# Attention over 16 images: GpSimd's wavelet work and row scatter in smaller pieces, two images per group loaded inside SBUF, another order of steps

## The diff under test

- GpSimd's rebuild is cut into 10 pieces instead of 5 and runs from one turn into the next (`tokr`); its analysis has 6 pieces instead of 5, from remainder 3 into remainder 0 (`toka`). Each piece has its own place in STEPS.
- VectorE's weighted sums of a group, before spread over the turns of remainder 0 and 1, are 10 pieces, all in the turn of remainder 1.
- The four row scatters of an image (`rows`, one step) become `rsc_0` to `rsc_3`, four steps across two turns.
- The first two images of every group are copied from `rec` into `x` inside SBUF, as before only those of group 0; the store to DRAM holds only the other two images. `x_landed` gives the count of the semaphore.
- The order of all steps in the list is new; `q` is one place earlier (n2, not f), the `p1` start at the head of a turn.

The diff, cut to its core:

```diff
@@ -328,20 +328,26 @@
-        STEPS = [("weights", "o"),
-                 ("p2_0", "t"), ("p1_7", "t"), ("av_3", "p"), ("shift_1", "t"), ("q", "f"), ("rk", "o"), ("tsum", "n2"), ("rows", "o"),
-                 ("p2_1", "t"), ("tsm", "n2"), ("ot_1", "p"), ("texp", "n2"), ("p1_0", "n"), ("sw_1", "t"), ("tgate", "n2"),
-                 ("p2_2", "t"), ("av_0", "t"), ("qlo", "f"), ("stq", "f"), ("p1_1", "n"), ("tprd_0", "n2"), ("k", "f"), ("otv_1", "p"), ("p1_2", "n"),
-                 ("aT", "p"), ("klo", "f"), ("tprd_1", "n2"),
-                 ("p2_3", "t"), ("p1_3", "n"), ("tprd_2", "n2"), ("out", "p"), ("tok_0", "n2"), ("shift_0", "n"), ("tok_1", "n2"),
-                 ("p2_4", "t"), ("res", "p"), ("av_1", "t"), ("ld", "n2"), ("p1_4", "n"), ("sw_0", "n"), ("nrm", "p"), ("stk", "f"),
-                 ("p2_5", "t"), ("v", "n"),
-                 ("p2_6", "t"), ("tok_2", "n2"), ("tok_3", "n2"), ("p1_5", "n"), ("ot_0", "t"), ("otv_0", "t"), ("hT", "p"), ("av_2", "t"),
-                 ("tokin", "n2"), ("tprd_3", "n2"), ("tprd_4", "n2"),
-                 ("p2_7", "t"), ("p1_6", "n"), ("tprd_5", "n2"), ("xT", "n2"), ("tok_4", "n2"), ("xb", "n2"), ("lg", "p"), ("tprd_6", "n2"),
-                 ("route", "p")]
+        STEPS = [("weights", "o"), ("p1_0", "n"),
+                 ("p2_0", "t"), ("ld", "n2"), ("tsum", "n2"), ("tsm", "n2"), ("qlo", "f"), ("av_3", "p"), ("sw_1", "t"), ("tokr_7", "f"),
+                 ("p1_1", "n"),
+                 ("p2_1", "t"), ("ot_1", "p"), ("stq", "f"), ("k", "f"), ("otv_1", "p"), ("texp", "n2"), ("tprd_0", "f"), ("tokr_8", "f"),
+                 ("toka_3", "f"), ("p1_2", "n"), ("tgate", "n2"),
+                 ("p2_2", "t"), ("aT", "p"), ("av_0", "t"), ("klo", "f"), ("tokr_0", "n2"), ("p1_3", "n"), ("tokr_1", "n2"),
+                 ("p2_3", "t"), ("toka_4", "f"), ("tprd_1", "f"), ("out", "p"), ("tprd_2", "f"), ("v", "n"), ("shift_0", "n"), ("stk", "f"),
+                 ("p2_4", "t"), ("res", "p"), ("tprd_3", "f"), ("tokr_2", "n2"), ("xT", "n2"), ("rsc_1", "o"), ("p1_4", "n"), ("tokr_3", "n2"),
+                 ("tprd_4", "f"), ("tokr_4", "n2"), ("sw_0", "n"), ("nrm", "p"), ("tprd_5", "f"), ("tokr_9", "f"), ("tprd_6", "f"), ("av_1", "t"),
+                 ("recout", "n2"),
+                 ("p2_5", "t"), ("p1_5", "n"), ("ot_0", "t"), ("otv_0", "t"), ("xb", "n2"), ("hT", "p"),
+                 ("p2_6", "t"), ("tprd_7", "f"), ("tprd_8", "f"), ("tokr_5", "n2"), ("p1_6", "n"), ("lg", "p"), ("tokr_6", "n2"), ("route", "p"),
+                 ("toka_0", "n2"),
+                 ("p2_7", "t"), ("p1_7", "n"), ("tprd_9", "f"), ("toka_1", "n2"), ("av_2", "t"), ("rk", "p"), ("rsc_2", "o"), ("shift_1", "n"),
+                 ("rows", "p"), ("rsc_3", "o"), ("rsc_0", "p"), ("toka_2", "n2"), ("toka_5", "f"), ("imgin", "n2"), ("q", "n2")]
 
         AHEAD = {"n2": 0, "f": -1, "n": -2, "t": -3, "p": -4, "o": -5}
+
+        def x_landed(i):
+            return 48 * (i // IPG) + (32 if i % IPG < 2 else 48)
...
             def rec_out(g):
                 sp.wait_ge(q["rec_ok"], 2 + g)
-                first = 2 * 32 if g == 0 else 0
-                sp.dma_start(rec_v[g][first:P], rec[first:P].rearrange("p r w -> p (r w)")).then_inc(q["rec_out"], 16)
+                sp.dma_start(rec_v[g][P // 2:P], rec[P // 2:P].rearrange("p r w -> p (r w)")).then_inc(q["rec_out"], 16)
 
             def direct(i):
                 for t in range(TPI):
-                    at = 32 * i + 16 * t
-                    sp.dma_start(x[i][:, t, :], rec[at:at + 16]).then_inc(x_in[i], 16)
+                    at = 32 * (i % IPG) + 16 * t
+                    sp.dma_start(x[i % 2][:, t, :], rec[at:at + 16]).then_inc(x_in[i % 2], 16)
...
-            def tokin(i):
+            def imgin(i):
                 if i % IPG == 1 and i // IPG + 2 < GROUPS:
                     image_in(i // IPG + 2)
+
+            def recout(i):
                 if i % IPG == 3 and i // IPG + 1 < GROUPS:
                     rec_out(i // IPG + 1)
...
-                sp.wait_ge(q["rec_out"], 16 * (i // IPG + 1))
-                sp.dma_start(x[i % 2][:], h0_v[i]).then_inc(x_in[i % 2], 16)
+                if i % IPG < 2:
+                    sp.wait_ge(q["rec_ok"], 2 + i // IPG)
+                    direct(i)
+                else:
+                    sp.wait_ge(q["rec_out"], 16 * (i // IPG + 1))
+                    sp.dma_start(x[i % 2][:], h0_v[i]).then_inc(x_in[i % 2], 16)
...
-            def columns(l):
-                lo, hi, _, _ = halves(l)
+            def columns_lo(l):
                 pair = (image if l == 1 else low[l - 1])[:].rearrange("p r (w two) -> p r w two", two=2)
-                c.run(nc.gpsimd.tensor_tensor(lo, pair[:, :, :, 0], pair[:, :, :, 1], ALU.add))
-                c.run(nc.gpsimd.tensor_tensor(hi, pair[:, :, :, 0], pair[:, :, :, 1], ALU.subtract))
+                c.run(nc.gpsimd.tensor_tensor(halves(l)[0], pair[:, :, :, 0], pair[:, :, :, 1], ALU.add))
+
+            def columns_hi(l):
+                pair = (image if l == 1 else low[l - 1])[:].rearrange("p r (w two) -> p r w two", two=2)
+                c.run(nc.gpsimd.tensor_tensor(halves(l)[1], pair[:, :, :, 0], pair[:, :, :, 1], ALU.subtract))
...
             def analyse(g, piece):
                 if piece == 0:
                     pool.wait_ge(q["img_in"], 16 * (g + 1))
                     pool.wait_ge(q["rec_ok"], g + 1)
-                    columns(1)
+                    columns_lo(1)
                 if piece == 1:
+                    columns_hi(1)
+                if piece == 2:
                     made()
                     rows_lo(1)
-                if piece == 2:
+                if piece == 3:
                     rows_hi(1)
-                if piece > 2:
-                    l = piece - 1
+                if piece > 3:
+                    l = piece - 2
                     made()
-                    columns(l)
+                    columns_lo(l)
+                    columns_hi(l)
                     made()
                     rows_lo(l)
                     rows_hi(l)
-                if piece == 4:
+                if piece == 5:
                     made()
                     pool.sem_inc(q["ana_ok"], 1)
...
+            def columns_back(l, side):
                 lo, hi, _, _ = halves(l)
                 dst = (back[l - 1] if l > 1 else rec)[:].rearrange("p r (w two) -> p r w two", two=2)
-                c.run(nc.gpsimd.tensor_tensor(dst[:, :, :, 0], lo, hi, ALU.add))
-                c.run(nc.gpsimd.tensor_tensor(dst[:, :, :, 1], lo, hi, ALU.subtract))
+                c.run(nc.gpsimd.tensor_tensor(dst[:, :, :, side], lo, hi, (ALU.add, ALU.subtract)[side]))
 
             def rebuild(g, piece):
                 if piece == 0:
                     pool.wait_ge(q["gate_ok"], g + 1)
+                    c.run(nc.gpsimd.tensor_scalar(back[3][:], low[3][:], gate[:, 0:1], None, ALU.mult))
+                    all_scaled(3)
+                    made()
+                    rows_back_lo(3)
+                    rows_back_hi(3)
+                if piece == 1:
+                    made()
+                    columns_back(3, 0)
+                    columns_back(3, 1)
+                    all_scaled(2)
+                if piece == 2:
+                    made()
+                    rows_back_lo(2)
+                    rows_back_hi(2)
+                    made()
+                    columns_back(2, 0)
+                    columns_back(2, 1)
+                if 3 <= piece < 6:
+                    scaled(1, piece - 3)
+                if piece == 6:
+                    made()
+                    rows_back_lo(1)
+                if piece == 7:
+                    rows_back_hi(1)
+                if piece == 8:
+                    made()
                     pool.wait_ge(q["rec_out"], 16 * g)
-                    if g == 1:
-                        for u in range(2):
-                            pool.wait_ge(x_in[u], 32)
-                    c.run(nc.gpsimd.tensor_scalar(back[3][:], low[3][:], gate[:, 0:1], None, ALU.mult))
-                if piece < 2:
-                    l = 3 - piece
-                    all_scaled(l)
-                    rows_back(l)
-                    columns_back(l)
-                if piece == 2:
-                    all_scaled(1)
-                if piece == 3:
-                    rows_back(1)
-                if piece == 4:
-                    columns_back(1)
+                    for u in range(2):
+                        pool.wait_ge(x_in[u], x_landed(IPG * (g - 1) + u))
+                    columns_back(1, 0)
+                if piece == 9:
+                    columns_back(1, 1)
                     made()
                     pool.sem_inc(q["rec_ok"], 1)
...
-            def tok(i, piece):
+            def toka(i, piece):
                 if i % IPG == 3 and i // IPG + 2 < GROUPS:
                     analyse(i // IPG + 2, piece)
+
+            def tokr(i, piece):
```

(96 more changed lines are left out.)

## What the kernel has to compute

```python
h = _L0_tok_ref(x, ...)        # per image: 3-level Haar analysis, gates by weighted sums, rebuild
    for _ in range(3):
        cur, h, v, d = _dwt2(cur); details.append((h, v, d))
    aw = sigmoid(cur.reshape(B, -1) @ Wa + ba); rec = cur * aw
    for (h, v, d), (Wd, bd) in zip(reversed(details), det_params):
        w = softmax(stack([h, v, d]).reshape(B, -1) @ Wd + bd)
        rec = _idwt2(rec, h * w[:, 0], v * w[:, 1], d * w[:, 2])
h = _layernorm(h + _L0_attn_ref(h, ...))   # 16 images of 256 tokens x 256, 16 heads of 16
    scores = einsum('bhqd,bhkd->bhqk', Q, K) * scale
    out = einsum('bhqk,bhkd->bhqd', softmax(scores), V) @ Wo.T + bo
h = _layernorm(h + _L0_ffn_ref(h, ...))    # 8 experts, top 2: the attention part scatters rows to them
h = _layernorm(h + _L1_attn_ref(h, ...))
h = _layernorm(h + _L1_ffn_ref(h, ...))
```

## Baseline

| what | value |
|---|---|
| median of 3 runs | 1462.86 us |
| the profiled execution: its time | 1469.06 us |
| its span | 1467.1 us |
| busy: PE, DVE, ACT, POOL | 1262.5, 956.9, 528.6, 712.7 us |
| PE busy, window 240 to 280 us (a group's wavelet work beside attention) | 36.93 of 40 us, clock 0.96 |
| DVE busy, the same window | 37.99 of 40 us |
| one rebuild on POOL with a row root between (187.70 to 213.14 us) | 25.4 us |
| one analysis on POOL with a row root between (220.99 to 236.10 us) | 15.1 us |
| waits 60 to 460 us: `top_a` (DVE) for PE L704 | 51.2 us, 49 times |

### Profiler output for the unedited kernel

One profiled execution on the slowest core, in us unless ns is written; L12 is line 12 of the kernel. 1 busy time (PEld: TensorE's weight loads), 2 busy tenths in 40 slices (PEclk: granted clock), 3 DMA queues, 4 the chain that ended last, 5 costly groups with the idle time before them and its releaser, 6 DMA issues. The chain is left out here.

```text
span 1467.1 us, 23655 instructions
## 1 busy us (share of the span) xinstructions
PE 1262.5 (86%) x6856; PEld 891.6 (61%) x6856; DVE 956.9 (65%) x2759; ACT 528.6 (36%) x999; POOL 712.7 (49%) x912
## 2 busy tenths in 40 slices
PE   1358989989999759999999658899995899999997
PEld 0245656656666436666666447777774567667675
DVE  6657989988887455555555578999985444444443
ACT  1025545546565412222222266666652111111111
POOL 6664286282222244445555246666663454544543
PEclk9869989989999769999999868887887899999999
DMA  6266646546874513211211242321000821101000
GB/s 175 49 103 111 116 79 133 84 84 141 168 149 108 200 47 107 72 63 62 65 60 53 80 143 94 103 90 48 22 16 30 295 98 32 33 29 32 27 18 12
DMA packets 88714, 125.79 MB, mean 86 GB/s; under 512 B 17728, under 2 KB 71630, under 8 KB 87632
## 3 DMA queue, kind: packets, MB, share of 16 engines
q1 hardware_dynamic: 68800, 84.61, 25.2%
q0 software_dynamic: 16416, 38.46, 8.4%
q10 hardware_dynamic: 3376, 1.22, 0.4%
HBM read 70.71 MB, written 31.01 MB: 69 GB/s over the span
## 5 line engine op out<-in xcount | busy, mean ns | idle before, releaser
L1064 DVE TENSOR_REDUCE top_a_a<-s_bank 128x4 f32<-128x1024 f32 x128 | 156.2, 1220 | 60.0 <-PE s_bank L704 54.9
L883 ACT ACTIVATE prob_a<-s_bank 128x1024 f32<-128x1024 f32 x128 | 130.6, 1020 | 42.1 <-PE s_bank L725 39.5
L2025 PE MATMUL ebank<-w,exT 128*128 x312 | 142.7, 601 | 0.7 <-ACT exT L2071 0.7
L2036 PE MATMUL ebank<-w,ehT 128*128 x624 | 141.2, 379 | 0.9 <-ACT ehT L2079 0.9
L1582 PE MATMUL mbank<-w2T_m,fhT_m 128*128 128x256 f32 x512 | 140.6, 437 | 0.0
L615 POOL DMA_INDIRECT rows_d<-h_a,row_i_a x64 | 64.6, 1009 | 152.9 <-DVE row_i_a L1149 138.2
L1262 PE MATMUL ebank<-w,exT 128*128 x284 | 135.5, 600 | 0.6 <-ACT exT L1309 0.6
L1274 PE MATMUL ebank<-w,ehT 128*128 x568 | 134.5, 380 | 0.8 <-ACT ehT L1315 0.8
L1219 POOL DMA_INDIRECT ex<-rows_d,tile_row x71 | 72.3, 1019 | 123.8 <-DVE ey L1347 108.7
L1582 PEld LDWEIGHTS mbank<-w2T_m,fhT_m 128*128 128x128 f32 x512 | 117.2, 229 | 22.3
L2036 PEld LDWEIGHTS ebank<-w,ehT 128*128 128x128 f32 x624 | 115.6, 190 | 15.7 <-issue 1.6
(11 more groups left out here) (350 smaller groups left out, 2696.3 us busy)
## 6 DMA issues: line engine op xcount, KB each, us to landing
w<-in_L_ffn_W SPq DMA_DIRECT2D x16, 1024.0 KB, 10.3
qs_a<-parts_q_a SPq DMA_DIRECT2D x96, 128.0 KB, 4.4
ks_a<-parts_k_a SPq DMA_DIRECT2D x96, 128.0 KB, 4.6
w<-in_L_ffn_w SPq DMA_DIRECT2D x16, 512.0 KB, 5.9
image_a<-in_x SPq DMA_DIRECT2D x4, 1024.0 KB, 8.3
ya_m<-y_d SPq DMA_DIRECT2D x16, 256.0 KB, 2.8
yb_m<-y_d SPq DMA_DIRECT2D x16, 256.0 KB, 3.1
b<-in_L_ffn_b SPq DMA_DIRECT2D x8, 512.0 KB, 9.4
```

What stands on the lines that cost most here:

```text
L883: nc.scalar.activation(prob[:, j % 4].rearrange("p g t s -> p (g t s)"), s2_bank[:].rearrange("p g s -> p (g s)"), ACT.Exp, scale=HD ** -0 ...
L1064: nc.vector.tensor_reduce(top[:, j].rearrange("p g t -> p (g t)"), s1_bank[:].rearrange("p g (t s) -> p (g t) s", t=TPI), axis=AX, op=ALU. ...
L2025: last = nc.tensor.matmul(bank[1 + n % 2][:], xT[j % 2][:, ch, :], w[:, bass.ds(e, 1), at:at + 512].rearrange("p a f -> p (a f)"), start=c ...
L2036: last = nc.tensor.matmul(bank[4 + j % 2][:, 0:D], hT[j % 2][:, f, :], w[:, bass.ds(e, 1), at:at + D].rearrange("p a d -> p (a d)"), start ...
```

## Measured

The edit saved 0.79% of the run time.

The changed kernel takes 1454.4 us against 1463.07 us before (medians of 8 executions each), 8.7 us or 0.6% less. The ratio on record is 0.9921 with a 95% interval of 0.9897 to 0.9945; the quotient of the two medians, 0.9941, lies near the upper end of it. One of the eight executions of the changed kernel took 3096.96 us, against 1449.93 to 1458.03 us of the others, and is not in the ratio. In 30 later executions the kernel before had a median of 1465.36 us, so the gain is some 9 to 11 us, 0.6 to 0.8%.

The account below looks back on a forecast made before the run. Plain attention turns were taken as bound by TensorE (39.60 of 40 us busy). Saving 5 us in each of 2 or 3 groups, less small new waits, gave 10 us: 1453 us, between 1438 and 1468 in 8 of 10 cases.

Parts of the forecast that it names:

- the excess of the turns with wavelet work: Attention stage: a group costs 18 us over plain turns, three groups about 55 us, all the change can reach.
- partly in the ramp: Start of attention: the first group lies partly in the pipeline's first passage, so 2 or 3 groups were counted as gaining.
- 5 us saved a group: Attention turns with wavelet work: a group's excess over plain turns falls from 18 us to 13.
- The crowded turn of sums: Attention turn with all weighted sums: 19 + 11 = 30 us of VectorE, near 8.5 us over a plain turn.
- The turns of the spread rebuild and analysis: Three attention turns: hold-ups fit VectorE's free 3.7 us in each, leaving estimated excesses of 1.5, 2.5 and 0.5 us.
- the hold-up of the prediction: Attention turns with wavelet work: VectorE is held up while GpSimd works, about 8 us a group.
- the SBUF copies: Image loading in steady turns: the shorter path of two images by SBUF lies off the path; no gain counted.
- The way to the other side: Attention: crowded turn idles TensorE, clock falls, plain turns gain 0.5 us waits; kernel takes 1472 us; chance of slower 0.18.

## Looking back

### Why the prediction was right in its number and not in its reason

The forecast was 1453 us, between 1438 and 1468, faster with 0.73. The kernel takes 1454.4 us against 1463.07 us (ratio 0.9921, 0.9897 to 0.9945). The size agrees, but by luck in part: the forecast was made of other terms than the measured gain.

**The main cause was missed: the start.** The kernel before let VectorE wait 10.93 us for GpSimd's analysis of group 1, and do five pieces of its weighted sums, ahead of the low part of image 0's q; the attention pipeline could not begin. In the new order q goes first (56.17 us instead of 66.08), and the first score product runs at 72.19 us instead of 82.24. With the five sums put back in front of q, and nothing else undone, the changed kernel took 1466.5 us, where the kernel before took 1465.36 us in the same series (ratio 0.9997): the whole gain is gone, and its trace differs by 11.1 us at the first exponential and by 0.3 us at most in any turn. With only the first group's sums moved behind q in the old kernel it took 1458.91 us, ratio 0.9961 (0.9935 to 0.9988), more than half of the gain. The prediction put the excess of the turns with wavelet work, 55 us, as all that the change could reach; it spoke of the first group only as "partly in the ramp" and took the ramp (the first passage through the pipeline) as given. The wait stood in the list of waits of the kernel before: `product_a` for GpSimd, 10.9 us, once; a single wait ahead of the first work of a pipeline is worth its full length, where 50 us of waits spread over steady turns may be worth nothing.

**"5 us saved a group" was too much.** The prediction summed the excess of a group's turns over turns without wavelet work: 13 us instead of 18. A turn is the time from the first exponential of one image to that of the next. Turns 5 to 8 and 9 to 12 exceed the plain 22.8 us by 16.7 and 15.5 us together; turns 4 to 7 and 8 to 11 before exceeded it by 18.5 and 16.8 us. That is 1 to 2 us a group instead of 5, so these turns give some 3 us where the forecast had 10.

- The crowded turn of sums was sized well: 8.5 us over a plain turn forecast, 8.9 and 7.7 us measured (31.7 and 30.5 us).
- The turns of the spread rebuild and analysis were undersized: 1.5, 2.5 and 0.5 us forecast, 3.9, 2.8 and 1.1 us measured in turns 6 to 8, and 3.7, 4.4 and -0.3 us in turns 10 to 12.

**That spreading matters was right, and its way was seen in part.** The prediction saw the price of GpSimd's long pieces in VectorE's instructions that are held up beside them. With the rebuild and the analysis each kept in one turn, the changed kernel took 1477.74 us, 23 us more. From the first exponential of the first image to that of the last this stretch grew by 26.4 us: TensorE was idle 10.0 us more, 6.7 of them in its wait for the norm `h_a`, and its products took 16.4 us more at a granted clock of 0.87 instead of 0.93. In two turns with this wait, 7.0 us together, the norm was late once because GpSimd's inverse root stood behind its pieces (2.6 us, which the prediction did not have) and then took 2.6 us itself; the other time the root was not behind a piece and the norm alone took 4.4 us beside GpSimd's instructions, the hold-up of the prediction. What each is worth over all turns was not taken apart. The part that the forecast had not priced is the clock: in those two turns it was 0.80 and 0.79, against 0.94 and 0.93 with the pieces spread. The Trainium skill, page "TensorE: Matmul & The Clock Gate", section "What's actually happening", has the clock depend on how busy TensorE was just before; by that rule idle time costs twice, and these two turns agree. Spreading also makes turn 3, in which the rebuild of group 1 ends and the analysis of group 2 begins, 18.9 us instead of 24.3, though it starts 2.7 us later.

**What ate the gain of spreading.** The new list is not better by itself: with the pieces together it is 0.8% slower than the old kernel. A part, by the lengths of the turns, is the crowded turn, the one with all ten sums (turns 4 and 5 together 53.4 us against 52.0, turns 8 and 9 together 54.4 against 51.5); it was not undone by itself. The split of the scatters is not shown to be a part. With all four issued together the kernel took 1449.55 us, ratio 0.9896 (0.9858 to 0.9935), which by the intervals may be the same; turns 12 to 15 took 22.3 us each instead of 22.5 to 24.2, but earlier turns were longer, and the whole stretch of 15 turns took 367.3 us against 367.4. What else in the list costs time was not taken apart.

**Right: the SBUF copies lie off the path.** The prediction gave nothing to the path inside SBUF for two images of a group and to the halved store. With all images from group 1 on loaded from DRAM again the kernel took 1456.12 us, ratio 0.9933 (0.9909 to 0.9958), the same by the intervals as the changed kernel's 0.9921.

**The way to the other side came partly true.** The prediction feared that the crowded turn leaves TensorE idle and its clock falls, and that every turn without wavelet work gets 0.5 us longer. The first is so: in turn 5, which holds ten sums, TensorE was busy 26.38 of 31.66 us at a granted clock of 0.84. Of the second, turns 14 and 15 took 24.2 and 23.9 us instead of 22.8, though not by new waits but at a granted clock of 0.93 while TensorE was busy 23.55 of 23.9 us, and turns 12 and 13 took no longer than before. Turns 16 and 17 were 4.2 us shorter together, and the unchanged rest took 2.8 us more. It was too little to turn the sign.

### What to carry to other kernels

Read the first passage through a software pipeline apart from its steady turns: an engine that walks a fixed list stands at the first step that isn't ready, and a step of the next group's work ahead of the first step of this group's costs its whole wait. If one engine serves several others in order, spread its long work so that the short step others wait for (here the inverse root) is not behind it, and so that a short instruction on the way to the next engine (here the norm) does not run beside it; its own busy time tells nothing of that. Undo the parts of a combined change one by one in the new kernel: here one part carried 11 us, one 23 us, one nothing, and one moved time between turns without changing their sum.

### What the runs showed of the hardware that was not expected

- TensorE's granted clock was 0.93 in two late turns in which it was busy 97 to 99% of the time (23.69 of 24.3 and 23.55 of 23.9 us). In both it had stood 0.30 us ahead of the transpose of the norm a few us before the clock fell; but the turn ahead of them had a gap of the same 0.30 us at the same place and kept 1.00. With the scatters together two turns of the same stretch (355.0 to 399.6 us) had 1.00 and as many products. The page "TensorE: Matmul & The Clock Gate" of the Trainium skill, section "What's actually happening", says that "activity releases the throttle"; here the clock was lost in turns that the profile shows busy, and the measurement decides. Why it fell is open.
- GpSimd's elementwise instructions lengthen VectorE's beside them, and its indirect scatters were not seen to: the norm of two 128x256 pieces took 1.63 us beside a GpSimd sum of 128x512, 4.42 us beside that sum and pieces of the analysis, and 0.77 us beside a scatter. Over attention one such piece had a mean of 747 ns in the changed kernel and 440 ns with the scatters together; but it had 731 ns in the kernel before, whose scatters are together too, so what counts is what the order of steps puts beside the norm. Row maxima read from PSUM kept their 1.22 us in every kernel (means 1220 to 1223 ns). The Trainium skill, page "SBUF — State Buffer", section "SBUF: two separate sides", has the pair of ports that VectorE and GpSimd share as an exclusive lock, held for a whole instruction; the numbers here agree with that.
- Executions of the unchanged kernel, on one core each of two chips, spread from 1459.97 to 1473.36 us, and the granted clock goes with the time: 0.914 and 0.913 at 1462.4 us, 0.907 at 1468.1 and 1470.2 us. A single profile can so lie 6 us above the median.
- The gain here doesn't add up from parts undone: 11 us and 23 us in a change that brings 9 to 11 us.
